# Two seams of a ten-phase transformer kernel: half an output projection inside the last mixing step, and low parts of a projection by TensorE and ScalarE

## What was changed

In the last mixing step TensorE does the eight projection tiles of groups 0 and 1 where the other steps do maxima for the next step; VectorE adds them to x within the step and takes the statistics of group 0. The out phase keeps groups 2 and 3. The ternary form of the second weight (`down1`) moves from VectorE to GpSimd, in three operations. In qk the low part is made by a matmul with -64 times the identity that takes the high part out of the tile in PSUM, and a second ScalarE eviction; VectorE no longer touches the tiles. The tiles use four PSUM banks instead of six, and six of the 26 first maxima units of att are issued within qk's last group.

```diff
-RING = 6
+HOISTED = (1, 1, 2, 2)
...
+        sums_of = [A, B, C[:, 0:2 * BANK], B]
+        rings = [C[:, n * BANK:(n + 1) * BANK] for n in range(TILES)]
...
+                def less_high(g, j):   # TensorE, qk
+
+                    pe.wait_ge(s["hi_done"], k["hi_done"] + g * (TILES - 1) + j + 1)
+                    src = QC[0][:, j * TOK + g * GTOK:j * TOK + (g + 1) * GTOK] if j < 2 else KC[0][:, g * GTOK:(g + 1) * GTOK]
+                    pe.matmul(rings[j], minus[:, :], src, start=False, stop=True,
+                              skip_group_check=True).then_inc(s["less_high"], 1)
...
+                def group(g, last):
+
+                    def early(j):
+                        if last:
+                            for n in range(sum(HOISTED[:j]), sum(HOISTED[:j + 1])):
+                                att_maximum(n)
...
+                    feature_tile(g, 0)
+                    if 0 < g and not last:
+                        transposes(k, g + 1)
+                    early(0)
+                    feature_tile(g, 1)
+                    less_high(g, 0)
+                    if g == 0:
+                        transposes(k, 1)
+                    early(1)
+                    feature_tile(g, 2)
+                    less_high(g, 1)
+                    early(2)
+                    value_tile(g)
+                    less_high(g, 2)
+                    early(3)
...
+                def projected(g, t):   # TensorE, mix
+
+                    if g == 0 and t == 0:
+                        pe.wait_ge(low_done, 5)
+                        pe.wait_ge(s["oh_ready"], k["oh_ready"] + MIXES)
+                        pe.wait_ge(s["ol_ready"], k["ol_ready"] + MIXES)
+                    if g == 1 and t == 0:
+                        pe.wait_ge(ternary_step, 1)
+                    outward_tile(g, t)
...
                             if ahead:
                                 maximum(w + 1, 1 - par, c)
+                            else:
+                                projected(c // GT, c % GT)
...
+            def outward_tile(g, t):
+
+                Wh, Wl = wo[0]
+                for c in range(DC):
+                    for n, (p, q) in enumerate(((AH, Wh), (AH, Wl), (AL, Wh))):
+                        mm = pe.matmul(sums_of[g][:, t * D:(t + 1) * D], view(p, g * GTOK + (c * TOK + t * P), (1, P)),
+                                       q[:, c * D:(c + 1) * D], start=(c == 0 and n == 0 and t % 2 == 0),
+                                       stop=(c == DC - 1 and n == 2), skip_group_check=True)
+                if t == GT - 1:
+                    mm.then_inc(s["y_ready"], 1)
...
             def outward(k):   # TensorE
...
+                for t in range(GT):
+                    outward_tile(2, t)
                 transposes(k.next, 0)
+                pe.wait_ge(s["resid"], k["resid"] + 2)
+                for t in range(GT):
+                    outward_tile(3, t)
...
                 for g in range(GROUPS):   # ScalarE, qk
                     high(g, 0)
+                    if 0 < g < GROUPS - 1:
+                        split_high(k, g + 1, (g + 1) % 2)
                     high(g, 1)
+                    low(g, 0)
+                    if g == 0:
+                        split_high(k, 1, 1)
                     high(g, 2)
+                    low(g, 1)
                     value(g)
+                    low(g, 2)
...
             def qk(k):   # VectorE
                 dve.wait_ge(s["resid"], k["resid"])
                 statistics(k, 1)
+                for g in range(1, GROUPS):
+                    normalise(k, g)
                     if g + 1 < GROUPS:
+                        statistics(k, g + 1)
+                    split_low(k, g, g % 2)
...
                         second_sums()   # VectorE, the last mixing step
                         ternary_first(2)
+                        ternary_second(2)
                     divide(w, 0)
                     maxima(4)
                     low(w, 0)
                     if not ahead:
-                        ternary_second(2)
+                        add_projected(0)
+                        dve.wait_ge(s["resid"], phases[3]["resid"] + 1)
+                        statistics(phases[3].next, 0)
...
                     divide(w, 1)
+                    if not ahead:
+                        add_projected(1)
                     low(w, 1)
-                    if not ahead:
-                        ternary_first(3)
-                        ternary_second(3)
...
             def outward(k):   # VectorE
                 normalise(k.next, 0)
+                add_projected(2)
                 split_low(k.next, 0)
+                add_projected(3)
...
+            def below(n):   # GpSimd, at the end of mix
+
+                _, src, dst = quant[n]
+                pool.wait_ge(ternary_step, 1)
+                nc.gpsimd.tensor_scalar(dst[:, :], src, lim[:, 4 + n:5 + n], None, ALU.is_lt).then_inc(ternary_pool, 1)
+
+            def above(n):   # GpSimd, in out behind rsqrt
+
+                _, src, dst = quant[n]
+                pool.wait_ge(ternary_pool, 1)
+                nc.gpsimd.tensor_scalar(src, src, lim[:, n:n + 1], None, ALU.is_gt).then_inc(ternary_pool, 1)
+                pool.wait_ge(ternary_pool, 2)
+                nc.gpsimd.tensor_tensor(dst[:, :], src, dst[:, :], ALU.subtract).then_inc(ternary_1, 1)
```

More of the change, by code:

```diff
@@ L183, in __init__ @@
         if kind == "qk":
-            n.update(tile_full=TILES * GROUPS, hi_done=(TILES - 1) * GROUPS, lo_done=(TILES - 1) * GROUPS, v_done=GROUPS)
+            n.update(tile_full=TILES * GROUPS, hi_done=(TILES - 1) * GROUPS, less_high=(TILES - 1) * GROUPS,
+                     lo_done=(TILES - 1) * GROUPS, v_done=GROUPS)
         if kind == "att":
@@ L282, in macaron_kernel @@
         identb = sb("identb", P, BF16)
+        minus = sb("minus", P, F16)
         stack = sb("stack", BAND, BF16)
@@ L311, in macaron_kernel @@
         turned_in, projected_in = [B, B, A, B], [A, A, C[:, 0:2 * BANK], B]
-        rings = [C[:, n * BANK:(n + 1) * BANK] for n in range(4)] + [B[:, n * BANK:(n + 1) * BANK] for n in range(2)]
+        sums_of = [A, B, C[:, 0:2 * BANK], B]
+        rings = [C[:, n * BANK:(n + 1) * BANK] for n in range(TILES)]
         QC = [QA[:, n * 2 * TOK:(n + 1) * 2 * TOK] for n in range(2)]
@@ L337, in macaron_kernel @@
         aparts_zeroed, aparts_in, sums_1_ready = (sem(k) for k in ("aparts_zeroed", "aparts_in", "sums_1_ready"))
-        low_done, credited = sem("low_done"), sem("credited")
+        low_done, credited, ternary_pool = sem("low_done"), sem("credited"), sem("ternary_pool")
         setup_step, high_done, pad_zeroed, pad_ready, v_pad, k_zeroed, out_done = (sem(k) for k in (
             "setup_step", "high_done", "pad_zeroed", "pad_ready", "v_pad", "k_zeroed", "out_done"))
-        band_zeroed, rows_set, ones_in, causal_step = (sem(k) for k in ("band_zeroed", "rows_set", "ones_in", "causal_step"))
+        band_zeroed, rows_set, ones_in, causal_step, minus_set = (sem(k) for k in ("band_zeroed", "rows_set", "ones_in", "causal_step", "minus_set"))
         band_in = [sem(f"band_in{n}") for n in range(BUFS)]
@@ L551, in qkv, with keys_of, queries_of, later @@
                     group(g, g % 2, g == GROUPS - 1)
+            def keys_of(h, b, at, n):
+                return KB[b][BAND * h:BAND * (h + 1), at:at + n]
+            def queries_of(h, b, at, n):
+                return QB[b][BAND * h:BAND * (h + 1), at:at + n]
+            def later(dst, at, h, g, rows, cols):
+                pe.matmul(bass.AP(dst.tensor, dst.offset + at + BAND * g, [dst.ap[0], [P, GT], [1, BAND]]),
+                          rows[BAND * h:BAND * (h + 1), g * P:(g + 1) * P],
+                          bass.AP(cols, BAND * h * BAND, [[BAND, BAND], [0, GT], [1, BAND]]),
+                          start=(g == 0), stop=False, skip_group_check=True)
+            def att_maximum(n):
+                use, (i, pair, u) = unit_use(n), unit(n)
+                b, dst = i % BUFS, slots[use % 2]
+                if n % UNITS == 0:
+                    pe.wait_ge(band_in[b], bands_landed(i))
+                if use > 1:
+                    pe.wait_ge(s["slot_free"], phases[7]["slot_free"] + use - 1)
+                if u == 0:
+                    parts = ((1, 0, P), (5, BANK, P))
+                elif u == 1:
+                    parts = ((2, 0, 2 * P), (6, BANK, 2 * P))
+                elif u == 2:
+                    parts = ((3, 0, 3 * P),)
+                elif u == 3:
+                    parts = ((7, BANK, 3 * P),)
+                elif u < 8:
+                    parts = ((u, 0, BANK),)
+                else:
+                    parts = [(qt, qt * P, P) for qt in range(GT * (u - 8), GT * (u - 7))]
+                    for g in range(GT):
+                        for h in range(2):
+                            later(dst[:, :], h * BANK, 2 * pair + h, g, later_rows, later_keys)
+                o = 0
```

(133 more changed lines are left out.)

## The program it belongs to

```python
x = x + 0.5 * _L0_ffn_ref(_layernorm(x), ...)    # ternary weights, relu squared, 256 -> 640 -> 256
x = x + _L0_attn_ref(_layernorm(x), ...)         # 16 heads of 16: the "mix" phase below
x = x + 0.5 * _L0_ffn_ref(_layernorm(x), ...)
x = x + 0.5 * _L1_ffn_ref(_layernorm(x), ...)    # ternary weights, gelu, 256 -> 1024 -> 256
x = x + _L1_attn_ref(_layernorm(x), ...)         # causal, 32 heads of 8, 8 kv heads
x = x + 0.5 * _L1_ffn_ref(_layernorm(x), ...)
```

## Where the time went without the edit

| | |
|---|---|
| median of 3 runs | 988.27 us (988.0 to 992.6) |
| the profiled execution's own time | 985.28 us, span 983.6 us |
| PE (TensorE matmul) busy | 831.2 us, 85% of the span |
| DVE (VectorE) busy | 729.3 us, 74% |
| ACT (ScalarE) busy | 635.2 us, 65% |
| POOL (GpSimd) busy | 113.8 us, 12% |
| chain that ended last | PE 54%, DVE 26%, ACT 11%, issue 5% |

### Profiler output for the unedited kernel

The page is one execution under the profiler, slowest core; times in us unless marked ns, Lnnn a source line. Parts: engine busy times, 40 slices in busy tenths (PEclk is TensorE's granted clock), DMA queues, the critical chain, the costliest instruction groups (busy, mean ns, idle before and its releaser), DMA issues.

```text
span 983.6 us, 24453 instructions
## 1 busy us (share of the span) xinstructions
PE 831.2 (85%) x9844; PEld 492.9 (50%) x9844; DVE 729.3 (74%) x1142; ACT 635.2 (65%) x1208; POOL 113.8 (12%) x203
## 2 busy tenths in 40 slices
PE   3878788999878888866799888888988889888897
PEld 2545466666655555533334444444444444445554
DVE  6778566666767777677958888888888888814764
ACT  7974445555527876632257777877787777875665
POOL 2213500000003232010000000000000000001220
PEclk9999889899989999997558999999999999999999
DMA  6000000000200000002000000000000000000001
GB/s 214 1 1 1 1 2 2 0 0 0 87 2 2 1 1 0 1 11 54 2 1 19 19 19 19 19 18 19 19 19 19 19 19 2 3 2 2 21 22 43
DMA packets 16009, 17.28 MB, mean 18 GB/s; under 512 B 5360, under 2 KB 12016, under 8 KB 15920
## 3 DMA queue, kind: packets, MB, share of 16 engines
q1 hardware_dynamic: 15920, 16.01, 5.8%
HBM read 7.35 MB, written 2.10 MB: 10 GB/s over the span
## 4 chain that ended last, share of the span: by engine, by line
PE 54%; DVE 26%; ACT 11%; issue 5%; POOL 1%; DMA 1%; DVEq 0%; SPq 0%; ACTq 0%; POOLq 0%
PE C L695 13%; DVE NMP L1404 9%; PE C L679 7%; PE B L497 6%; PE C L483 4%; ACT work L1105 4%; PE A L774 4%; PE C L630 3%; DVE work L1297 3%; DVE bn L1252 3%; DVE X L1286 2%; ACT KT L1105 2%; PE C L826 2%; PE C L846 2%; DVE NM L1479 1%
## 5 line engine op out<-in xcount | busy, mean ns | idle before, releaser
L1105 ACT ACTIVATE work<-C 128x512 f32<-128x512 f32 (+1 forms) x428 | 209.7, 559 | 90.5 <-PE C L679 90.4
L1404 DVE TENSOR_REDUCE NMP<-B 128x2 f32<-128x1024 f32 (+4 forms) x160 | 177.8, 1111 | 30.7 <-PE B L661 30.7
L1404 DVE TENSOR_REDUCE NMP<-A 128x2 f32<-128x1024 f32 (+4 forms) x160 | 177.7, 1111 | 20.3 <-PE A L661 19.7
L679 PE MATMUL C<-KA 32*128 32x128 f16 (+3 forms) x1152 | 167.0, 282 | 17.5 <-ACT work L1105 10.8
L679 PEld LDWEIGHTS C<-KA 32*128 32x128 f16 x1152 | 71.2, 94 | 132.5 <-ACT work L1105 81.2
L1105 ACT ACTIVATE KT<-C 128x512 f32<-128x512 f32 (+1 forms) x212 | 105.3, 557 | 33.4 <-PE C L679 33.3
L695 PE MATMUL C<-work,VG 128*32 128x128 f32 (+3 forms) x1536 | 111.1, 403 | 8.1 <-ACT OT L1092 6.3
L483 PE MATMUL C<-work,up_w 128*128 128x512 f16 x416 | 109.2, 384 | 6.6 <-DVE up_w L1674 4.7
L497 PE MATMUL B<-down_w,work 128*128 128x256 f16 x640 | 83.3, 273 | 27.4 <-DVE work L1297 26.6
L497 PEld LDWEIGHTS B<-down_w,work 128*128 128x128 f16 x640 | 59.7, 98 | 59.1 <-DVE work L1297 35.9
L1297 DVE TENSOR_TENSOR work<-work 128x512 f16<-128x512 f32 x80 | 63.2, 805 | 31.6 <-ACT work L1017 31.6
(11 more groups left out here) (223 smaller groups left out, 1449.0 us busy)
## 6 DMA issues: line engine op xcount, KB each, us to landing
KA<-QA SPq DMA_DIRECT2D x48, 64.0 KB
KA<-QA SPq DMA_DIRECT2D x96, 32.0 KB
X<-x SPq DMA_DIRECT2D x4, 512.0 KB, 8.3
out<-X SPq DMA_DIRECT2D x4, 512.0 KB, 2.9
QA<-fc SPq DMA_DIRECT2D x1, 1024.0 KB, 5.0
QA<-down SPq DMA_DIRECT2D x1, 1024.0 KB, 7.5
KA<-NMT SPq DMA_DIRECT2D x64, 2.0 KB
VS<-qkv SPq DMA_DIRECT2D x1, 768.0 KB, 9.6
```

The costliest lines, as they stand in the source:

```text
L679: mm = pe.matmul(C[:, o:o + w], keys_of(h, b, kt * P, P), queries_of(h, b, qh * BANK + q, w), start=(n == 0 and SETS[x] not in DIAGONAL), ...
L1105: nc.scalar.activation(PR1[n % 3][:, h * BANK:h * BANK + w], C[:, st % 3 * BANK:st % 3 * BANK + w], ACT.Exp, scale=float(HD1) ** -0.5).the ...
L1404: nc.vector.tensor_reduce(dst, src, AX_X, ALU.max, negate=True).then_inc(s["slot_free"], 1)
```

## Expected

The prediction took a chain through TensorE and VectorE in turn to bound the first seam, and VectorE's pacing of the projection the second. Its sum was 988.3 - 8 - 10 = 970 us, range 954 to 981.

## Timing with the edit

The edit saved 2.5% of the run time.

The changed kernel takes 965.08 us, median of 4 runs (964.47 to 965.67), against 990.28 us for the kernel before in the same session: a ratio of 0.9748, 95% interval 0.9719 to 0.9777. That is 25.2 us less. The profiled execution took 964.93 us, with a span of 963.2 us. Busy times moved little (PE 822.2 us, DVE 720.0, ACT 640.8, POOL 130.8); what moved is where the engines wait.

What follows compares the result with a forecast made beforehand.

Steps and rivals of the forecast that it cites:

- First seam: From the last mixing step to the next feed-forward: 10 to 12.5 us instead of 19.5, gain about 8 us.
- GpSimd's ternary work is off the path: End of the mixing phase: GpSimd's ternary operations were not to lengthen the chain; no separate size given.
- Second seam: Second projection and first row maxima: low parts off VectorE save some 7 us; maxima finish about 10 us earlier.
- The attention iterations behind them keep their pace: Attention iterations behind the first row maxima: pace unchanged, no separate term in the sum.
- way to slower: Start of attention: half clock lasting one iteration longer would cost about 20 us, giving 990 us; slower 0.05.

## Review

### Why the prediction was right, and where its sum was not

**The main cause.** The two seams make the kernel faster: 8.8 us of the chain at the end of the mixing phase and 9.35 us over the second projection and the first row maxima, 18.1 us in all between the two profiles. Each came out alone, with the other seam left as it was: with only the mixing side changed, the chain from the start of the last mixing step to the last addition ahead of the second projection took 144.10 us, against 152.91 before and 144.13 with the whole change; with only the projection side changed, the chain from that addition to the first published maxima took 47.53 us, against 56.49 before and 47.14 with the whole change. The first figure is firm: left unchanged, that stretch took 152.91 and 152.95 us in two profiles. The second has some clock in it: the unchanged projection took 56.49 us in one profile, with two falls of the granted clock, and 55.10 in the other, with one. So the seams are worth 16 to 18 us.

**The forecast of 970 us (954 to 981) against 965.08.** The direction and both seams were right: 8 us were forecast for the first and 10 for the second. The 18 us are thus confirmed, though so near a match is partly luck, since the second seam measures 7.6 to 9.35 us by which profiles are compared. The measured gain was 25.2 us.

**First seam.** The step was to end 3.5 us later and 10 to 12.5 us were to pass, in all, from the old end of the step to the next feed-forward, instead of 19.5; measured were 3.1 and 10.7. The eight projection tiles of about 0.66 us now stand on the chain, but the step grew by only 3.1 us, since TensorE had idle time there before (busy 4.89 of 8 us). The two token groups that remained ran at a granted clock of 1.00, 2.62 us for the one on the chain, where the first group had taken 5.14 at 0.52. "GpSimd's ternary work is off the path" was wrong, and with it the path behind the step. Forecast were two groups and a transpose on TensorE, 6.5 us; the chain there holds VectorE's normalisation (4.00 us), the transposes (1.09) and one group (2.62), so that the sum came out near by another path, which was luck. GpSimd's 5.45 us comparison ran from 284.68 us, and VectorE's normalisation, which began at 285.80, took 4.00 us instead of 1.68; one of its four instructions took 2.89 us where the median is 0.48. With GpSimd made to wait for it, the normalisation took 1.66 us and the chain was the forecast one, 2.78, 0.87 and 2.63 us. That wait brought no gain: GpSimd's last operation then held up a subtraction of the feed-forward (2.26 us instead of 0.69), TensorE stood idle for it and went on at half clock (1.89 us for eight matmuls that take 0.87 to 1.06), and the stretch got 1.6 us longer. The Trainium skill, "SBUF — State Buffer", section "Who interferes with whom", says that a VectorE instruction with two inputs in SBUF contends with a GpSimd instruction that reads SBUF, and calls the ports that the two share an exclusive lock. The traces agree on who is hit (the normalisation and the subtraction have two SBUF inputs; VectorE's additions from PSUM into x kept 0.68 us beside GpSimd's last operation, and 0.69 beside its comparison in the run with the wait), and only in part on the lock: only the first instruction of the normalisation was held, the other three took about 0.48 us each and finished at 289.88 us, before GpSimd's comparison did (290.13), while the held subtraction in the run with the wait ended at 295.84 us, behind GpSimd's operation (295.28).

**Second seam.** Forecast were 4.8 us of VectorE and 6.3 us of TensorE a group, some 7 us from the low parts less a little, and 10 in all. The pace came as forecast: VectorE's normalisations of two groups began 4.92 us apart and TensorE's transposes 6.16, against 8.72 before. Measured: the low parts by TensorE and ScalarE 6.1 us and the six early maxima units 3.2, from a run of the whole change without the early units (50.38 us for the stretch, against 47.14 with them). Six units of 1.05 us could have given 6.3; the first of them started only at 435.33 us, when the transfers that bring its operands had landed, nine of them, issued by the sync engine one after the other from 428.36.

**"The attention iterations behind them keep their pace" was the step that failed.** Two of them did not, which made the gain larger than forecast: from the first to the third publication of maxima the changed kernel took 52.02 us and the kernel before 60.67, and neither has changed work there. While VectorE reduces the first row maxima, TensorE is about half busy even at half clock (3.14 of 6 us), and its granted clock has fallen from 2.4 to 1.2 GHz. In the kernel before it was still at 1.2 after 40 us in which TensorE was busy for 38, and without a pause from 486 to 496; in the changed one it was back at 2.4 by 479 us, after TensorE had been busy without a pause from 468. With filler matmuls between the maxima of the kernel before, the clock stayed at 2.4 and those iterations took 48.33 us, so the half clock had cost 12.3 us there, some 6 us an iteration. The prediction's way to slower had put one more iteration at half clock at 20 us, which is too much: the first two of the kernel before took 29.58 and 31.09 us, against 25 at full clock. The clock also fell near the end of attention in the changed kernel's profile, and that took 5.4 us back. The Trainium skill, "TensorE: Matmul & The Clock Gate", Part 1, says that activity of TensorE releases the half clock. The kernel before with fillers and the return at 479 us agree; the 40 busy us at half clock in the kernel before agree badly, and so does the changed kernel with fillers, whose clock fell near 470 us behind 24 us in which TensorE was busy for 22.9.

**What stays open.** The profiled pair has 3.2 us net from the clock (8.65 won, 5.4 lost). In the medians it must be 7 to 9 us, 25.2 less the seams, which is worked out by subtraction and not shown. One comparison at like clock bears the seams out: with the mixing side alone changed, the one run at a mean clock of 0.958 took 975.6 us, and the changed kernel at 0.958 to 0.963 took 964.47 to 965.67, some 10 us less, about the second seam. Why the half clock ends sooner is not settled. It did so in the profiles of the changed kernel, of the one without early units, of the projection side alone and of the one with GpSimd delayed (50.06 to 52.23 us for the two iterations), but not with the mixing side alone (64.23), nor in the changed kernel with fillers (59.51). Nor is it fixed for a kernel: five runs of the one with GpSimd delayed took 963.05 us at a mean clock of 0.959 and 972.08 to 976.91 at 0.940 to 0.946; all four runs of the changed kernel had the higher clock, one of ten with the mixing side alone. So 16 to 18 us belong to the change, and the rest to a clock that differs from run to run.

### What to carry to other kernels

Put the work of a phase that only waits for old data into the idle slots of the phase ahead, and look in the timeline at which engine then has the last word at the seam. An engine "off the path" is off it only if it takes nothing from the one that is on it: check two-input VectorE work against what GpSimd reads at that time. And cut the chain at fixed events and compare stretch by stretch before a difference of medians is credited to an edit; stretches with no changed work show what the clock gave or took.

### What the runs showed of the hardware that was not expected

- TensorE stayed at 1.2 GHz for 40 us while busy for 38 of them, 486 to 496 us without a pause, and came back in another kernel with the same instructions at that place after it had been busy without a pause from 468 to 478 us. With fillers in the changed kernel the clock fell near 470 us, behind 24 us in which TensorE was busy for 22.9.
- Half clock at the start of attention and near its end mostly exclude each other in these eight profiles: the five profiles with a first pair of iterations of 48.33 to 52.23 us have a remainder of 433.98 to 436.68 us, while two of the three with a long pair (60.67 and 59.51) have 428.56 and 428.54; the third (64.23) has 432.25, and a fall of the clock behind attention (0.79 in 876 to 884 us). No run here explains it.
- A GpSimd comparison of 128x2048 fp32 values took 5.45 us with an fp32 result and 7.51 us with an fp16 result with a VectorE instruction that read the same tile running beside its first 2.2 us; VectorE's own comparison of that size took 1.28 us.
